# Issue round of the late gathers in the exponential stage of a graph network kernel

## The edit

In its rounds of the exponential stage GpSimd ran the gather of late step j in round j - 6, as the first entry of the round; now it runs it in round j - 4, still as the first entry. GpSimd's other entries, the other engines and the four buffers stay as they are. TensorE sums step j in round j - 2 as before.

```diff
@@ -1190,7 +1190,7 @@
                         pool.wait_ge(*st.at("own_product"))
                     if j < LATE:
                         gather(pool, st, j)
-                staggered(N_TILES, [(-EARLY, gather_late), (1, norm), (S + 1, spread), (T, clear)], EARLY)
+                staggered(N_TILES, [(-4, gather_late), (1, norm), (S + 1, spread), (T, clear)], EARLY)
```

## What the kernel has to compute

```python
h = jnp.maximum(_layernorm(x, axis=-1), 0.0)
# second layer
h = tangent @ W.T + b
sums = jax.ops.segment_sum(h[src], dst, num_segments=N)
deg = jax.ops.segment_sum(jnp.ones_like(dst, dtype=h.dtype), dst, num_segments=N)
neigh = sums / jnp.maximum(deg, 1.0)[:, None]
n = jnp.maximum(jnp.linalg.norm(neigh, axis=-1, keepdims=True), EPS)
x = x + jnp.tanh(n) * neigh / n
# third layer
h = jnp.maximum(_layernorm(x, axis=-1), 0.0)
alpha, beta = h @ wc, h @ wn
```

## Baseline

| What | Value |
|---|---|
| time, median of 3 (lowest to highest) | 4453.21 us (4452.41 to 4457.11) |
| the profiled execution's own time | 4453.22 us |
| its span | 4451.1 us |
| TensorE matmul busy (share of the span) | 3973.3 us (89%) |
| VectorE busy | 2937.0 us (66%) |
| ScalarE busy | 2390.9 us (54%) |
| GpSimd busy | 2482.9 us (56%) |
| granted TensorE clock, mean | 0.925 of full |
| the stage of the change | about 2,450 to 2,850 us |
| busy there, 2,445 to 2,845 us: TensorE, VectorE, ScalarE, GpSimd | 316.01, 289.61, 245.39, 187.44 us |

### One profiled run, no edit

How to read it: one execution, slowest core, us unless ns; L and a number is a source line. 1 busy time by engine, 2 the same in 40 slices (tenths; PEclk the granted TensorE clock), 3 DMA queues, 4 the chain that set the end, 5 groups by cost and what they waited for, 6 DMA issues and landing times. The chain is left out here.

```text
span 4451.1 us, 65045 instructions
## 1 busy us (share of the span) xinstructions
PE 3973.3 (89%) x18443; PEld 1934.2 (43%) x18443; DVE 2937.0 (66%) x4935; ACT 2390.9 (54%) x5748; POOL 2482.9 (56%) x2401
## 2 busy tenths in 40 slices
PE   4699999999999999989967687899899979998698
PEld 3244444554445544434411233444354538666332
DVE  8565677446775457767655777677677756777577
ACT  0155566555663346657755666566434433555499
POOL 0000677765770047755477545477688867777232
PEclk6599999999999999999955799999999986999799
DMA  0398666766667776679854778766655547888598
GB/s 5 117 318 297 213 203 199 173 175 198 204 200 236 262 225 203 197 232 308 264 147 135 225 255 260 231 205 195 184 189 186 188 156 214 269 273 266 204 359 308
DMA packets 492101, 965.59 MB, mean 217 GB/s; under 512 B 98638, under 2 KB 101070, under 8 KB 491747
## 3 DMA queue, kind: packets, MB, share of 16 engines
q1 hardware_dynamic: 358772, 645.06, 43.8%
q0 software_dynamic: 132976, 316.38, 25.2%
HBM read 706.13 MB, written 358.38 MB: 239 GB/s over the span
## 5 line engine op out<-in xcount | busy, mean ns | idle before, releaser
L609 PE MATMUL psum<-w_out,ring 128*128 128x512 f16 x5760 | 1345.5, 384 | 106.5 <-DVE ring L1037 103.3
L1249 POOL DMA_INDIRECT ring<-Z,index_d x799 | 799.6, 1001 | 592.7 <-DMA Z<-ring 317.3
L609 PE MATMUL psum<-w_own,room 128*128 128x512 f16 x3840 | 995.7, 381 | 22.4 <-DMA room<-HT 21.0
L1305 DVE SCALAR_TENSOR_TENSOR acc<-psum,inverse_d,acc 128x512 f32 x956 | 716.1, 749 | 323.6 <-PE psum L1268 186.6
L609 PEld LDWEIGHTS psum<-w_out,ring 128*128 128x128 f16 x5760 | 553.7, 99 | 731.1 <-DVE ring L1037 138.6
L1283 ACT ACTIVATE sel_ring<-square,ones 128x128 f16<-128x128 f16 x1195 | 478.2, 400 | 544.7 <-PE psum L1268 542.9
L897 ACT ACTIVATE ring<-psum 128x512 f16<-128x512 f32 x480 | 286.3, 597 | 865.5 <-PE psum L793 833.7
L609 PEld LDWEIGHTS psum<-w_own,room 128*128 128x128 f16 x3840 | 374.2, 98 | 492.5 <-DMA room<-HT 45.8
L1267 PE MATMUL psum<-ring,sel_ring 128*128 128x512 f16 x1038 | 409.4, 394 | 74.1 <-issue 37.0
L1268 PE MATMUL psum<-ring,sel_ring 128*128 128x512 f16 x1038 | 411.9, 397 | 0.0
L1276 ACT ACTIVATE square<-lane_row,minus_d 128x128 f16<-128x128 f32 x956 | 382.1, 400 | 32.7 <-PE psum L1268 5.1
(11 more groups left out here) (272 smaller groups left out, 6225.1 us busy)
## 6 DMA issues: line engine op xcount, KB each, us to landing
HT<-ring SPq DMA_DIRECT2D x320, 256.0 KB, 3.9
Z<-ring SPq DMA_DIRECT2D x320, 256.0 KB, 4.0
room<-HT SPq DMA_DIRECT2D x320, 256.0 KB
AGG_A<-sums SPq DMA_DIRECT2D x160, 264.0 KB, 4.1
acc<-in_L_gnn_bs SPq DMA_DIRECT2D x160, 256.0 KB, 4.6
X<-acc SPq DMA_DIRECT2D x160, 256.0 KB, 4.3
room<-X SPq DMA_DIRECT2D x160, 256.0 KB, 3.3
acc<-in_x SPq DMA_DIRECT2D x80, 256.0 KB, 5.5
```

Of the source, the lines that this page charges most:

```text
L609: ins = nc.tensor.matmul(bank_[:], left[:, a, k, :], w[:, b, k, :], start=(k, a, b) == PARTS[0], stop=(k, a, b) == PARTS[-1])
L1249: pool.indirect_dma_start(out=step_rows(st, i), out_offset=None, in_=Z_LAST if st.order is order_s else Z, in_offset=bass.IndirectOffsetOn ...
L1305: dve.scalar_tensor_tensor(its, banks[bank + i % 4][:], st.order["inverse"][:, bass.ds(t, 1)], its, ALU.mult, ALU.add).then_inc(sem["added ...
```

## Expected

The prediction took order inside the queues, no single engine, to bound the late-gather stretch. VectorE's 42.6 us wait plus 27 us of slow matmuls made 70 us; half, 35 us, gave 4,418 us, range 4,388 to 4,451.

## On the chip

The edit saved 1.1% of the run time.

| | before | after |
|---|---|---|
| time, median of 3 (lowest to highest), us | 4453.21 (4452.41 to 4457.11) | 4409.6 (4395.49 to 4410.31) |
| ratio, 95% interval | | 0.989 (0.9858 to 0.9921) |
| span of the profiled execution, us | 4451.1 | 4407.8 |
| first late gather to first gather of the next sum, us | 405.0 (2444.3 to 2849.3) | 353.8 (2447.5 to 2801.3) |
| first to last transpose of the stage, us | 357.8 (2481.6 to 2839.4) | 310.6 (2480.8 to 2791.4) |

The kernel became 43.6 us faster, 1.1%. The stage itself lost 51.2 us. Of that 47.2 us lie between its first and its last transpose: a round there went from 357.8 / 79 = 4.53 us to 310.6 / 79 = 3.93 us. Another 4.0 us lie ahead of the first transpose (37.3 us from the first late gather before, 33.3 us after).

The account below looks back on a forecast made before the run.

Parts of the forecast that it names:

- No engine sets the pace, the order inside the queues does: At about 2,450 to 2,850 us, VectorE, TensorE and the transfers each leave gaps; order inside the queues holds up the round.
- GpSimd's wait all but goes: GpSimd's 136.3 us wait before its late gathers nearly vanishes; the norm and root start 2 to 3 us earlier.
- VectorE's 42.6 us can leave the path: In the late-gather stretch, VectorE's wait for the root, 16 times, 42.6 us in all, can go from the path.
- The halving: Of 70 us that the path can lose, half was taken, 35 us, for waits returning elsewhere and transfers holding back.
- The slow matmuls, 16 x 1.7 = 27 us: Twelve TensorE matmuls after idle time took 4.45 us against 2.75; 1.7 us lost at the lower clock, 16 times.
- the bound of 70 us: The most the path can lose: 42.6 us of VectorE's wait plus 27 us of slow matmuls.
- The transfers hold a quicker round back: Transfers, whose busy share reached 0.91 at 307 GB/s in one late stretch, would hold back a quicker round.
- The first rounds gain less: During the first rounds the gain is smaller, as gathers issued ahead of a norm now come behind it; no size given.
- The way to the slower side: Gathers land late, TensorE waits 1 us in most of 79 late steps, slow matmuls follow: 4,480 us; chance of slower 0.14.

## Looking back

### Why the prediction was right, and what it mis-sized

**Main cause.** In the kernel before, GpSimd's gather waited for a sum that TensorE made in that same round. Behind it, once in four rounds, stood the norm (1.3 us) and the root of the variance (1.03 us), and VectorE stood at the head of its next round until the root was there, 42.6 us in all. Behind VectorE's shift stood the low half of the transposed tile, and TensorE's product needs that. The change lets the gather wait for a sum two rounds older. VectorE's wait is gone, TensorE's wait for the low half fell from 63.8 to 28.1 us, and the kernel from 4453.21 to 4409.6 us. It is shown from three sides, on a second chip. With GpSimd's old wait added to the changed kernel, and the gather left late, the gain was gone (4469.28 us against 4447.74 for the kernel before). With GpSimd untouched and only VectorE's shift moved behind the low half, the whole gain was there (4403.49). With only the root moved ahead of the gather it was there too (4403.06).

**No engine sets the pace, the order inside the queues does: right.** VectorE is busy 212 of 280 us in the middle of the stage before, and 235 after; TensorE 227 and 253. The same work is packed closer. The Trainium skill ("TensorE: Matmul & The Clock Gate", section "Architectural detail: the array is 16× 32×32, not 1× 128×128") says that VectorE and ScalarE take their queue strictly first in, first out, and GpSimd too on each of its cores. By that rule it is the place in the queue that counts, and the trace agrees: one entry moved on VectorE or one on GpSimd is worth 44 us.

**GpSimd's wait all but goes: too strong.** It fell from 136.3 to 57.1 us, and its wait before the norm, for ScalarE's squares, rose from 7.9 to 27.3 us. It did no harm: VectorE has no wait for the root in the list any more, and in the group looked at the root ended 3.6 us ahead of the shift. The norm and the root did not need GpSimd free of waits, only early enough. The norm's own earliness is not what pays most: with only the norm moved ahead of the gather, VectorE kept 26.0 us of wait and the kernel 15 us of the loss (4419.01 us).

**VectorE's 42.6 us can leave the path: right.** All of this wait is gone, and TensorE, which stood behind it, waits 35.7 us less for the low half. The prediction added 27 us for slow matmuls, took the 70 us for a bound, and then half of it, 35 us, because waits would come back elsewhere and the transfers would hold the round back. The time between the first and the last transpose fell by 47.2 us, the kernel's by 43.6. The halving was the step that missed most, by some 10 us.

**The slow matmuls, 16 x 1.7 = 27 us: mis-sized.** The granted clock between 2,485 and 2,785 us was 0.94 before and 0.99 after. With two levels, 1.0 and 0.5, that is 0.06 x 2 x 300 = 36 us at the lower one before and 6 us after. Work takes twice as long there at most, so 30 us less of it is worth at most 15 us, an estimate. The prediction had put the loss of one group on all sixteen. In the kernel before, the clock was below 1.00 in only 8 of the 14 windows of 20 us from 2,505 to 2,785 us. It also read the product that took 2.75 us as two rounds later; it is the next one.

No run separates the clock's part from the standing, but TensorE's own account nearly closes, as an estimate: 35.7 us less of waiting for the low half and 15 us for the clock are 51 us, against 47.2 between the transposes. Worked out in the same way it is 29.5 + 18 = 48 us against 47.9 with only the shift moved, 32.7 + 12 = 45 against 45.0 with only the root moved, and 13.9 + 9 = 23 against 21.8 with only the norm moved. So the clock's part is about a third of the gain at most. That the forecast of 4,418 us came within 9 us is in part luck: the bound of 70 us was some 20 us too high, and the halving took off too much.

**The transfers hold a quicker round back: not seen.** Their share rose from 0.78 to 0.90 and the rate from 259 to 301 GB/s, and ScalarE's wait for the stores of the transposed tiles did not grow (31.6 us before, 26.6 after). The Trainium skill ("Trainium Kernel Development and Optimization", section "Key Constraints") says that transfers issued from SyncE and from GpSimd share the same 16 DMA engines. The trace fits that, as far as it goes: in the changed kernel the late gathers, which run beside SyncE's loads and stores, took 4.7 us in the median from issue to landing and 6.5 at the longest (20 of the 79 have a landing on record), while 78 gathers of the sum stage before this one took 3.4 and at the longest 3.6 in the kernel before. That kernel has no landing of a late gather on record. With only the root moved, so with the gathers in their old round, they took 4.8 and 6.4 us, so the later issue did not make them slower.

**The first rounds gain less, since gathers issued ahead of a norm now come behind it: right.** From the first late gather to the first transpose it took 33.3 us instead of 37.3. That is 4.0 us less in some 20 rounds, or 0.2 us a round, against 0.6 us a round between the transposes. ScalarE's wait for the norm there fell from 8.1 to 2.6 us, but TensorE now stood for gathers that GpSimd issued right behind a norm. In the changed kernel, 2,462 to 2,486 us:

```profile
2469.84 0.23 POOL L1138 TENSOR_SCALAR small<-small 128x4 f32<-128x4 f32 x1
...
2470.56 1.16 POOL L1249 DMA_INDIRECT w_own<-Z,index_d  x1 [0.49 <-issue]
...
2475.06 0.58 PE L1267 MATMUL psum<-w_own,sel_ring 128*128 128x512 f16 x1 [2.59 <-issue]
...
2478.45 1.16 POOL L1249 DMA_INDIRECT w_own<-Z,index_d  x1 [0.19 <-issue]
...
2484.33 0.59 PE L1267 MATMUL psum<-w_own,sel_ring 128*128 128x512 f16 x1 [2.44 <-issue]
```

The gather of 2470.56 landed 4.4 us after its issue and that of 2478.45 after 5.8, each 0.1 us before the matmul that needs it. The profile names no releaser for these two waits, but the landings show what ended them.

**The way to the slower side, gathers that land late: real, but only in the first rounds, and small in the change.** Its price, 4,480 us, does not follow from the terms that the prediction gave: 79 waits of 1 us, less 42.6 us that the root gives back, are some 4,490 us before any slow matmul. With the change TensorE's waits listed as "issue" rose from 3.0 to 8.7 us between 2,437 and 2,495 us, the two above among them. Later a round of 3.9 us makes two rounds of lead 7.9 us, longer than the longest landing of 6.5 us, and TensorE waits for no gather. When the old wait was added to the late issue, the first rounds lost more: 9.2 us of waits that the trace puts down to gathers, 17.9 us of "issue", and 51.1 us to the first transpose instead of 37.3.

### What to carry to other kernels

Look for a wait at the head of an in-order queue that work behind it does not share, and follow what stands behind the one that waits: here a prefetch with slack of several rounds held a 1 us operation on GpSimd, which held VectorE, which held TensorE. Such a chain can be cut at any link, by asking for an older semaphore value, by putting the small operation ahead of the wait, or by moving the one that waits behind work that does not need it; each of the three gave the same 44 us here. Count the wait that stands ahead of work others need (VectorE's 42.6 us), not the longest wait in the list (GpSimd's 136.3 us, part of which went when only VectorE's order was changed), and keep the prefetch's lead above its longest landing, in the short first rounds too.

### What the hardware showed unasked

The clock fell around an idle time of 2.67 us on TensorE, and another idle time of the same length left it alone. Windows of the kernel before (length, busy us of TensorE, its weight load, VectorE, ScalarE, GpSimd; granted clock, DMA share, GB/s):

```profile
2653.00:2655.00 2.00, 0.00 (x0) 0.00 (x0) 2.00 (x4) 2.00 (x5) 1.99 (x2) 1.00 0.27 54
2655.00:2657.00 2.00, 1.75 (x6) 0.73 (x7) 1.93 (x8) 0.70 (x4) 0.07 (x1) 0.70 0.98 359
2657.00:2659.00 2.00, 2.00 (x6) 0.60 (x5) 2.00 (x6) 0.00 (x0) 0.00 (x0) 0.50 0.76 213
2659.00:2661.00 2.00, 2.00 (x12) 1.20 (x11) 1.25 (x2) 0.39 (x1) 0.09 (x1) 0.95 1.00 385
```

While TensorE stood, the granted clock was still 1.00 (2.4 GHz). It fell to 0.50 (1.2 GHz) after TensorE had work again, from 2655.25 us, and was back before 2,661 us; the twelve matmuls took 4.45 us. Some 117 us earlier TensorE had stood just as long, and the clock stayed:

```profile
2538.32 2.76 PE L609 MATMUL psum<-w_out,ring 128*128 128x512 f16 x12 [2.67 <-DVE ring L1037]
```

```profile
2536.00:2538.00 2.00, 0.00 (x0) 0.00 (x0) 2.00 (x4) 2.00 (x6) 1.97 (x2) 1.00 0.29 41
2538.00:2540.00 2.00, 1.68 (x8) 0.80 (x9) 1.93 (x7) 0.67 (x3) 0.14 (x1) 1.00 0.91 320
```

Before another product, which started at 2635.99 us after 3.36 us of idle time, the clock was already down to 0.66 between 2,635 and 2,636 us, while TensorE still stood. Of the 13 idle times of 2.5 us and more ahead of a product between 2,500 and 2,760 us, eight had slow matmuls behind them and five had none, the longest of all (3.41 us) among these. So the length of one idle time does not tell whether the clock falls. Where it does, the price is paid in the product behind, and that is where to look for it.
